# A graph layer's edge work split from its node work: one pass over edge tiles writes message rows, one pass over node blocks sums them

## What was changed

Everything up to the second layer is as before. Then:

- A new preparation section works out, for every edge, one over the number of edges of its destination, and lays this and the edge indices out by edge tile (`inv_t`, `idx_t`).
- A new edge pass runs over the 392 dense tiles of 128 consecutive edges, four at a time, whatever blocks they belong to. It gathers both rows of each edge, transposes them, forms the hidden values with W1 as the stationary operand and 512 edges as moving columns (b1 comes in with the gelu on ScalarE), applies W2 to every edge, adds b2, multiplies by one over the count and stores the message rows (`m_rows`).
- The far pass and the main pass now go over the same far and near tiles as before, four at a time. They load 128 consecutive message rows at each tile's start and sum them by a product with the one-hot matrix, into a transposed result. Gathers, hidden layer, W2 and the count are gone from both. The main pass loads the partial sums, adds them, and feeds U1 directly with the transposed sum; U1 runs with 512 moving columns. The layer norm's scaling moves to ScalarE, gamma to GpSimd.

```diff
--- before.py
+++ after.py
-        GW = HID + 4
-        part1 = dram("part1", [NX + 1, P, GW])
+        m_rows = dram("m_rows", [EPAD, D])
+        part1 = dram("part1", [NX + 1, P, P])
...
+        inv_d = dram("inv_d", [EPAD, 1])
+        sb = sb_in(outer)
+        idx_t = sb("idx_t", [P, NQ, 4, 2], I32)
+        inv_t = sb("inv_t", [P, NQ, 4])
...
+                    link(nc.vector.tensor_copy(dd[:, :], ext[:, :, 1]))
+                    nc.vector.tensor_tensor(opens[:, :], dd[:, 1:NB + 1], dd[:, 0:NB], ALU.not_equal).then_inc(t_ch, 1)
+                    count[0] += 1
+                    link(nc.vector.tensor_tensor(closes[:, :], dd[:, 1:NB + 1], dd[:, 2:NB + 2], ALU.is_equal))
+                    nc.vector.tensor_tensor(opens[:, :], opens[:, :], place[:, :], ALU.mult).then_inc(t_ch, 1)
+                    count[0] += 1
+                    link(nc.vector.scalar_tensor_tensor(closes[:, :], closes[:, :], 65536.0, place[:, :], ALU.mult, ALU.add))
+                    nc.vector.tensor_tensor_scan(run_a[:, :], opens[:, :], nought[:, :], 0.0, ALU.max, ALU.add).then_inc(t_run, 1)
+                    nc.vector.tensor_tensor_scan(run_b[:, ::-1], closes[:, ::-1], nought[:, :], 1048576.0, ALU.min,
+                                                 ALU.add).then_inc(t_run, 1)
...
+                    nc.vector.tensor_scalar(run_a[:, :], run_a[:, :], carried[:, 0:1], -1.0, ALU.max, ALU.add).then_inc(t_ch, 1)
+                    count[0] += 1
+                    link(nc.vector.tensor_scalar(run_b[:, :], run_b[:, :], carried[:, 1:2], None, ALU.min))
+                    link(nc.vector.tensor_tensor(run_b[:, :], run_b[:, :], run_a[:, :], ALU.subtract))
+                    nc.vector.reciprocal(run_b[:, :], run_b[:, :]).then_inc(t_inv, 1)
...
+                m_g = m_rows[0:EPAD].rearrange("(g j p) d -> g p j d", j=4, p=P)
...
+                        def emit(i, q, live, edge_t):
+                            g, _, _ = before(i, q, 0, 4)
+                            if live(0):
+                                held(sp, m_hid, 2 * (g - 3))
+                                sp.dma_start(ef[q][:, :], edge_t[:, bass.ds(4 * P * g, 4 * P)]).then_inc(m_ef[q], 16)
+                            if live(4):
+                                g4, q4, _ = before(i, q, 4, 4)
+                                held(sp, m_mo, g4 + 1)
+                                sp.dma_start(m_g[bass.ds(g4, 1)].rearrange("g p j d -> (g p) j d"), mo[q4][:, :, :]).then_inc(m_st[q4], 16)
...
+                                past(pool, m_turn, 2 * (g - 3))
+                                held(pool, m_idx, g + 1)
+                                for c in range(2):
+                                    for j in range(4):
+                                        nc.gpsimd.indirect_dma_start(
+                                            out=got[q][:, c, j, :], out_offset=None, in_=h1[:, :],
+                                            in_offset=bass.IndirectOffsetOnAxis(ap=idx5[q][:, j, c:c + 1], axis=0)).then_inc(m_got[q], 16)
...
+                                pe.wait_ge(m_got[q], 128 * turn)
+                                for c in range(2):
+                                    past(pe, (m_src, m_dst)[c], g - 1)
+                                    for j in range(4):
+                                        ins = nc.tensor.transpose(psT[u][c][:, j, :], got[q][:, c, j, :], ident[:, :])
+                                    ins.then_inc(m_turn, 1)
+                            if live(1):
+                                pe.wait_ge(m_src, g1 + 1)
+                                pe.wait_ge(m_dst, g1 + 1)
+                                pe.wait_ge(m_ef[q1], 16 * turn1)
+                                for c in range(2):
+                                    hid = slice(c * P, (c + 1) * P)
+                                    past(pe, m_gelu, 2 * (g1 - 1) + (c + 1))
+                                    nc.tensor.matmul(psH[c][:, :], W1s[:, 0, hid], gT[q1][:, 0, :], start=True, stop=False)
+                                    nc.tensor.matmul(psH[c][:, :], W1s[:, 1, hid], gT[q1][:, 1, :], start=False, stop=False)
+                                    nc.tensor.matmul(psH[c][:, :], W1e[:, hid], ef[q1][:, :], start=False, stop=True).then_inc(m_hid, 1)
+                            if live(2):
+                                pe.wait_ge(m_gelu, 2 * g2 + 2)
+                                past(pe, m_mb, g2 - 1)
+                                for j in range(4):
+                                    for c in range(2):
+                                        ins = nc.tensor.matmul(psM[u][:, j, :], G[q2][:, c, j * P:(j + 1) * P], W2s[:, c, :],
+                                                               start=(c == 0), stop=(c == 1))
+                                ins.then_inc(m_w2, 1)
+                        pipelined(pe, emit, ITER, 2, 4, REST)
...
+                                act.wait_ge(m_turn, 2 * g + 1)
+                                past(act, m_hid, 2 * (g - 3))
+                                nc.scalar.copy(gT[q][:, 0, :], psT[u][0][:, :, :].rearrange("p j e -> p (j e)")).then_inc(m_src, 1)
+                            if live(1):
+                                past(act, m_w2, g1 - 3)
+                                for c in range(2):
+                                    act.wait_ge(m_hid, 2 * g1 + (c + 1))
+                                    nc.scalar.activation(G[q1][:, c, :], psH[c][:, :], ACT.Gelu, bias=b1c[:, c:c + 1]).then_inc(m_gelu, 1)
...
+                                dve.wait_ge(m_turn, 2 * g1 + 2)
+                                past(dve, m_hid, 2 * (g1 - 3))
+                                nc.vector.tensor_copy(gT[q1][:, 1, :],
+                                                      psT[1 - u][1][:, :, :].rearrange("p j e -> p (j e)")).then_inc(m_dst, 1)
+                            if live(3):
+                                dve.wait_ge(m_w2, g3 + 1)
+                                past(dve, m_mo, g3 - 3)
+                                nc.vector.tensor_tensor(mb[q3][:, :, :], psM[1 - u][:, :, :], by_four(b2B), ALU.add).then_inc(m_mb, 1)
+                                dve.wait_ge(m_mb, g3 + 1)
+                                past(dve, m_st[q3], 16 * (turn3 - 1))
+                                nc.vector.tensor_tensor(mo[q3][:, :, :], mb[q3][:, :, :],
+                                                        inv_t[:, bass.ds(g3, 1), :].rearrange("p o j -> p j o").to_broadcast([P, 4, D]),
+                                                        ALU.mult).then_inc(m_mo, 1)
...
+                        def load_rows(sp, i, q):
+                            g, _, _ = before(i, q, 0, 4)
+                            _, starts = nc.values_load_multi_w_load_instructions(
+                                ctl[0:1, 0, bass.ds(K * g + step0, K)], engines=[mybir.EngineType.SP], min_val=0, max_val=E)
+                            held(sp, u_agg, g - 3)
+                            for k in range(K):
+                                sp.dma_start(rows[q][:, k, :], m_rows[bass.ds(starts[k], P), :]).then_inc(u_rows[q], 16)
+
+                        def one_hots(dve, i, q):
+                            g, _, _ = before(i, q, 0, 4)
+                            past(dve, u_agg, g - 3)
+                            nc.vector.tensor_tensor(
+                                oh[q][:, :, :], by_four(iota_f),
+                                dloc[:, bass.ds(K * g + step0, K)].rearrange("p (k o) -> p k o", o=1).to_broadcast([P, K, P]),
+                                ALU.is_equal).then_inc(u_oh, 1)
+
+                        def sums(pe, i, q, lag, psA):
+                            g, q, turn = before(i, q, lag, 4)
+                            pe.wait_ge(u_oh, g + 1)
+                            pe.wait_ge(u_rows[q], 16 * K * turn)
+                            for k in range(K):
+                                ins = nc.tensor.matmul(psA[q % 2][:, k, :], rows[q][:, k, :], oh[q][:, k, :], start=True, stop=True)
+                            ins.then_inc(u_agg, 1)
+
...
+                                        for k in range(K):
+                                            forerunner = acc[q1][:, k - 1, :] if k else acc[(q1 - 1) % 4][:, K - 1, :]
+                                            past(dve, u_sum, K * g1 + k)
+                                            nc.vector.scalar_tensor_tensor(acc[q1][:, k, :], forerunner,
+                                                                           same[:, bass.ds(K * g1 + k, 1)], psA[q1 % 2][:, k, :],
+                                                                           ALU.mult, ALU.add).then_inc(u_sum, 1)
...
+                            def load_parts(eng, kind, i, q, ks):
+                                g, _, _ = before(i, q, 0, 4)
+                                _, slots = nc.values_load_multi_w_load_instructions(
```

(167 more changed lines are left out.)

569 lines of the change are left out of this document (271 added, 298 removed).

## The program it belongs to

```python
h = jnp.maximum(_layernorm(x), 0.0)
msg_in = jnp.concatenate([h[src], h[dst], edge_features], axis=-1)   # 128 + 128 + 64
m = gelu(msg_in @ W1 + b1) @ W2 + b2                                # 320 -> 256 -> 128
msum = segment_sum(m, dst, num_segments=N)
cnt = segment_sum(ones, dst, num_segments=N)
agg = msum / jnp.maximum(cnt, 1.0)[:, None]
comb = jnp.concatenate([h, agg], axis=-1)
upd = gelu(comb @ U1 + b3) @ U2 + b4                                # 256 -> 256 -> 128
v = upd + h
out = x + (v - mean(v)) / sqrt(var(v) + eps) * gamma + beta
```

## Baseline

| | us |
|---|---|
| two timed executions, median | 3881.61 (3877.55 and 3885.66) |
| span of the profiled execution | 3875.9 |
| TensorE matmuls busy | 2531.6 (65% of the span) |
| TensorE weight loads busy | 2264.8 (58%) |
| VectorE busy | 2092.5 (54%) |
| GpSimd busy | 2161.4 (56%) |
| ScalarE busy | 1046.7 (27%) |
| DMA | 544.53 MB, mean 140 GB/s |

### Profiler output for the unedited kernel

One profiled execution on the slowest core, in us unless ns is written; L12 is line 12 of the kernel. 1 busy time (PEld: TensorE's weight loads), 2 busy tenths in 40 slices (PEclk: granted clock), 3 DMA queues, 4 the chain that ended last, 5 costly groups with the idle time before them and its releaser, 6 DMA issues. The chain is left out here.

```text
span 3875.9 us, 83820 instructions
## 1 busy us (share of the span) xinstructions
PE 2531.6 (65%) x16155; PEld 2264.8 (58%) x16156; DVE 2092.5 (54%) x9546; ACT 1046.7 (27%) x2516; POOL 2161.4 (56%) x2619
## 2 busy tenths in 40 slices
PE   2555000000002666666988799999999999999998
PEld 2444000000001566555777688888988989888887
DVE  6666222221224756883333256666666666666666
ACT  2666000000000023442222223333333333333332
POOL 0000577775773023447777566666666666666664
PEclk7989555555555588998999899999999999999999
DMA  2555566664666688994444444444444444444443
GB/s 65 155 154 154 143 157 157 157 157 92 137 133 117 176 246 265 301 302 119 118 117 114 105 109 119 117 120 117 119 120 118 119 120 119 118 121 117 120 120 88
DMA packets 796901, 544.53 MB, mean 140 GB/s; under 512 B 153553, under 2 KB 747162, under 8 KB 796828
## 3 DMA queue, kind: packets, MB, share of 16 engines
q1 hardware_dynamic: 604636, 302.75, 29.8%
q0 software_dynamic: 73216, 174.24, 17.2%
q10 hardware_dynamic: 118976, 66.80, 6.6%
HBM read 368.72 MB, written 174.75 MB: 140 GB/s over the span
## 5 line engine op out<-in xcount | busy, mean ns | idle before, releaser
L1243 POOL DMA_INDIRECT got<-h,idx x1120 | 1092.9, 976 | 343.9 <-issue 322.9
L772 POOL DMA_INDIRECT rowsm<-h_proj,idxkm x392 | 375.7, 958 | 505.6 <-DMA idxkm<-in_srcdst 387.0
L943 PE MATMUL psAf<-rows4f,ohf 128*128 128x128 f32 x352 | 88.4, 431 | 861.9 <-DMA rows4f<-edge_proj 830.7
L943 PEld LDWEIGHTS psAf<-rows4f,ohf 128*128 128x128 f32 x352 | 76.4, 321 | 873.9 <-DVE ohf L910 837.3
L1259 POOL TENSOR_TENSOR rstd<-ve,half 128x2 f32<-128x2 f32 x196 | 146.9, 749 | 306.7 <-issue 269.1
L1449 DVE TENSOR_TENSOR v<-psMm,h 128x256 f32<-128x256 f32 x196 | 83.2, 425 | 359.8 <-PE psMm L1330 359.8
L1369 ACT ACTIVATE uT<-psUm,b3c 128x256 f32<-128x256 f32 x392 | 164.6, 471 | 408.5 <-PE psUm L1339 408.5
L1005 PE MATMUL psAm<-rows4m,ohm 128*128 128x128 f32 x784 | 175.3, 309 | 145.1 <-issue 96.0
L1337 PE MATMUL psUm<-nT,U1s 128*128 128x256 f32 x784 | 242.9, 391 | 0.7 <-ACT nT L1365 0.7
L1339 PE MATMUL psUm<-nT,U1s 128*128 128x256 f32 x784 | 233.2, 379 | 0.0
L1005 PEld LDWEIGHTS psAm<-rows4m,ohm 128*128 128x128 f32 x784 | 132.7, 212 | 161.3 <-issue 161.2
(11 more groups left out here) (229 smaller groups left out, 7256.1 us busy)
## 6 DMA issues: line engine op xcount, KB each, us to landing
part<-part SPq DMA_DIRECT2D x392, 130.0 KB, 2.2
h_proj<-pj SPq DMA_DIRECT2D x98, 260.0 KB
xb<-in_x SPq DMA_DIRECT2D x98, 256.0 KB
sdm<-s_dst ACTq DMA_DIRECT2D x56, 448.0 KB
edge_proj<-rowsm SPq DMA_DIRECT2D x56, 448.0 KB
rows4m<-edge_proj SPq DMA_DIRECT2D x98, 256.0 KB
x<-in_x SPq DMA_DIRECT2D x98, 256.0 KB
x1b<-xo POOLq DMA_DIRECT2D x98, 256.0 KB
```

The source lines that it names most:

```text
L772: nc.gpsimd.indirect_dma_start(out=rows[q][:, k, :], out_offset=None, in_=h_proj[:, :], in_offset=bass.IndirectOffsetOnAxis(ap=idxk[q][:, ...
L943: ins = nc.tensor.matmul(psA[q][:, k, :], oh[q][:, k, :], rows[q][:, k, :], start=True, stop=True)
L1243: nc.gpsimd.indirect_dma_start(out=got[q1][:, k, c, :], out_offset=None, in_=h1[:, :], in_offset=bass.IndirectOffsetOnAxis(ap=idx5[q1][:, ...
```

## Forecast, written ahead of the run

Gathers were to bound the edge pass, VectorE the far pass, with the main pass priced by TensorE columns: 1770 unchanged + 35 preparation + 980 edge + 125 far + 667 main + 60 filling, draining and weights = 3637 us; predicted 3640, range 3550 to 3770.

## Measured

Change in run time: +2.3%.

| | us |
|---|---|
| before, two timed executions | 3881.61 (3877.55 to 3885.66) |
| after, two timed executions | 3972.82 (3970.21 to 3975.44) |
| ratio | 1.0233, 95% interval 1.0202 to 1.0264 |
| profiled execution after | time 3970.21, span 3968.4 |

The changed kernel is 2.3% slower. Lines of its page: the busy time of the engines, and the strips of 40 slices of 99.2 us.

What follows compares the result with a forecast made beforehand.

Steps and rivals of the forecast that it cites:

- the edge pass is bound by gathers: 98 x 10.0 = 980 us: New edge pass: eight gathers take 10.0 us a group, TensorE's 8.2 us waits behind them; 980 us for 98 groups.
- The price of a gather: Edge pass, GpSimd: 0.94 us for one gather and 0.30 us until the next, 10.0 us for a group's eight.
- the strongest way to a slower kernel: Edge pass: TensorE, waiting for gathers, drops clock; group about 16 us, 590 us more, 4230 us; slower overall given 0.03.
- forecast at 125 us by VectorE's additions: Far pass without gathers: VectorE bounds it, about 3 us for four tiles, 42 x 3 = 125 us against 460.
- The additions: Far pass, VectorE: four chained additions for four tiles, under 0.48 us each, besides a one-hot.
- forecast at 667 us from counting matmul columns: New main pass: 3,584 columns and four transposes for four blocks, 6.8 us on TensorE, 98 x 6.8 = 667 us.
- TensorE's work for a group of the edge pass: Edge pass: four tiles stream 4,096 matmul columns and eight transposes, about 8.2 us on TensorE.
- The preparation: New section before the second layer: serial transfers and scans add about 35 us.
- the edge pass and the new main pass together cost what the old main pass cost: Second layer: edge and new main pass together 1647 us against 1626 us for the old main pass alone.

## Review

### Why the prediction was wrong

The kernel was forecast at 3640 us, clearly faster, and took 3972.8 us, 2.3% slower than the 3881.6 us before.

**The main cause.** In the new edge pass VectorE copies the gather indices of a group, and in its program this copy stands behind the eviction of an older group's W2 product. That product stands, in TensorE's program, behind the transposes of rows that GpSimd has just gathered. So the gathers of group n+2 cannot start before those of group n have landed and TensorE has gone through the transposes, a hidden layer and a W2 product. VectorE's steps of one turn, which the printed diff does not show in full (cuts marked "...", comments added):

```python
if live(0):      # indices of group g
    past(dve, m_got[q], 128 * (turn - 1))
    nc.vector.tensor_copy(idx5[q][:, :, :],
                          idx_t[:, bass.ds(g, 1), :, :].rearrange("p o j k -> p (o j) k")).then_inc(m_idx, 1)
if live(1):      # transposed rows of group g-1
    ...
if live(3):      # eviction of W2, group g-3
    dve.wait_ge(m_w2, g3 + 1)
    ...
```

The loop took 25.6 us for two groups, where GpSimd needs 20.0 (sixteen gathers of 1.25 us from start to start), and the pass 1268 us. GpSimd stood idle for 270 us in it, waiting for indices. With the index copy moved to GpSimd, one turn ahead, and nothing else changed, the kernel took 3716.9 us, 4.1% less than the kernel before the whole change (ratio 0.9593, interval 0.9576 to 0.9610); with the copy left on VectorE and the eviction put off by one turn instead, 3718.5 us. With the loop left in place and two of the six products of the hidden layer left out, it took 3831.9 us: TensorE's work is part of the loop and costs time although TensorE is not full. The loop alone costs about 255 us, and turns a gain of 4% into a loss of 2.3%.

**The step that failed.** The prediction took eight gathers of a group as 10.0 us and made that the whole price of a group, with TensorE waiting: "so the edge pass is bound by gathers: 98 x 10.0 = 980 us". The pass took 1268 us, 12.9 us a group. The price of a gather was right: 0.94 us and 0.30 us to the next, and with the loop broken the gathers ran at 10.0 to 10.2 us a group. Wrong was to take the time of the engine with the most to do for the pass's time without going round the waits. All that was needed stood in the kernel's code: the order of VectorE's three steps (indices of group g, copy of g-1, eviction of g-3), the gathers' wait for the indices, and TensorE's order (transposes of g, hidden layer of g-1, W2 of g-2). The buffers are four deep, which looks ample, but the loop of waits closes after two groups. The kernel before copied indices on GpSimd itself, ahead of the gathers; the move of that copy was not looked at. Its line in the profile before:

```profile
L1236 POOL COPY idx<-idx 128x4 int32 (+1 forms) x280 | 51.7, 185 | 18.1 <-POOLq L55 17.9
```

**Landing.** A gather took 2.4 to 3.5 us from issue to landing in the changed kernel, 2.5 at the median. In a stream of gathers that is hidden, and in the loop it is paid once each turn. The Trainium skill, in "DMA: Bandwidth & Descriptors", section "Anatomy of one DMA — SWDGE (gpsimd) path", gives a transfer that GpSimd issues about 2.0 us of fixed time; the trace's 2.5 us for 64 KB agrees roughly.

**The clock.** The forecast named, as the strongest way to a slower kernel, that TensorE, waiting for gathers, falls to its lower clock, at a cost of 590 us. The kernel became slower, but not by that. In the changed kernel TensorE stood idle for 5.9 us, and the eight transposes and the first two hidden matmul instructions after that took 1.96 and 1.91 us; later ones of the same kinds took 1.04 and 1.02, about half, which are the two levels of 1.2 and 2.4 GHz. The mean granted clock of the pass was 0.86. With the index copy moved to GpSimd, and so the loop broken, TensorE still waited for gathers in each group, 1.3 and 1.5 us in the two that were read, and the clock was granted at 0.99. So the lower clock came with the loop and went with it. It lengthened the loop somewhat: from the start of the transposes to the eviction it was 11.1 us in the changed kernel, on the mean of 39 turns in which GpSimd waited over 2 us for indices, and 8.9 us with the loop broken. That share, at most 2.2 of the 5.6 us by which the loop exceeds GpSimd's 20.0, is read from the traces and was not tested by itself; without it the loop would still be the longer. The Trainium skill, in "TensorE: Matmul & The Clock Gate", section "HAM oscillation — how this bites in real kernels", describes a kernel whose TensorE waits for a transfer in each tile and begins each tile at the lower clock; the trace agrees where the wait was 5.9 us, with transposes of 1.96 us behind it.

**The far pass** was forecast at 125 us by VectorE's additions and took 206 us. The additions were priced high enough (0.347 us each against "under 0.48"). What was missing is SyncE: the register work for four start rows, four loads of rows and one store for each group fill its stream for 4.4 us, with 0.4 us of waiting in 180. With two of the four row loads given to the idle ScalarE, the matmuls of the pass went through in 142 us instead of 195 and the kernel took 3911.6 us; SyncE's stream was still without a wait, at 3.3 us a group. The pass also had 44 groups of four tiles where the forecast had 42. The forecast counted the work of the computing engines, and never what it takes to issue the transfers.

**What held.** The main pass, forecast at 667 us from counting matmul columns, took 697 us with its filling and draining. TensorE's work for a group of the edge pass, forecast at about 8.2 us, was 8.8 us busy with the loop broken (866.5 us for 98 groups), still less than the gathers. The preparation put off the first layer's projection by 29 us (its first matmul from 71.4 to 100.1 us), against 35 forecast. That the edge pass and the new main pass together cost what the old main pass cost holds only with the loop broken, and then within 4%: 1025 and 697 us against 1667. Hence a gain of 4% there and not the 6% forecast; the far pass's 80 us are the largest part of what is missing.

### What to carry to other kernels

When a pass is rebuilt as a software pipeline, write down each engine's order of steps with the lag of each, and go round every loop of waits: the time of one turn divided by the groups that it spans bounds the group from below, as the busy time of each engine does. A tiny instruction that feeds the bounding engine, here a 0.16 us copy of indices, belongs ahead of everything in its engine's order that waits for that engine's results, or what stands ahead of it is put off by a turn; two engines that each wait for the other, neither of them full, point to such a loop. And where a pass issues many transfers with addresses read at run time, the issuing engine's own instructions are to be counted like any engine's.

### What the runs showed of the hardware

Three numbers were not expected. Of the 4.4 us that SyncE spent on a group of the far pass, the issues themselves are 1.7 us (0.333 us for each of four loads of 128 rows of 512 bytes, 0.41 us for one store of four times as much); the rest is the table load, register work and the short gaps between 28 instructions. With two of the loads moved to ScalarE, SyncE's table load went from 0.30 to 0.69 us at the median, and why is open. And in the far pass, where TensorE was busy 90 of 205 us and stood idle about 2.4 us before each burst, the granted clock was 0.50, the lower level, while in the edge pass with the loop broken, with 1.3 to 1.5 us idle in every 10 us, it was 0.99.
